# Sheaf phase of a four-layer graph network: closed-form orthogonal frames, full-width VectorE operations, ScalarE filling them

## What was changed

It makes these edits.

- The frame is computed another way. The first two columns of the triangular matrix and two further vectors, which are orthogonal to both, written out in closed form, make two pairs of columns (`basis`, dimension 2 is the pair). In each pair only one Gram-Schmidt step is needed, and both pairs go through it in the same operations. The third and fourth column are stored in the other order, so `ORDER` = (0, 1, 3, 2).
- All operations are over all 64 matrices or 32 tiles at once. Most are `do`, so the next one waits for it.
- The second bias comes into `pp` by one matmul of a row of ones with `brow` (384 columns). ACT copies `entries` out of PSUM by five operations (`entries_out`) into `low` and `basis`. DVE waits for `filled` and PE for it before `pp` is written again. ACT waits for `used`, after which `basis` is free.
- The lengths are inverted before the root: DVE makes `inverse`, ACT its root `rn`, and the columns are scaled before the frames are multiplied. `dis` of the source is multiplied into the table row instead, which makes a row 96 numbers (384 bytes) in place of 100 (400 bytes). The tiles `gnorm`, `rnorm`, `coef` go.
- `along` of the next block moves from before the messages to between `sized` and the wait for the root.

```diff
-WS = 2 * H16 + F + 4
+WS = 2 * H16 + F
...
-            dve.tensor_copy(src_tab[:, :, 0:2 * H16 + F], out[:, :, 0:2 * H16 + F])
+            dve.tensor_copy(src_tab[:, :, 0:2 * H16], out[:, :, 0:2 * H16])
+            dve.tensor_tensor(src_tab[:, :, 2 * H16:WS], out[:, :, 2 * H16:WS], keep["dis"][:, :].rearrange("p (c o) -> p c o", o=1).to_broadcast([P, NC, F]), ALU.mult)
...
+        low = ph.sb("low", [P, MT, 6])
+        basis = ph.sb("basis", [P, MT, 2, 2, 4])
+        prod = ph.sb("prod", [P, MT, 2, 2, 4])
+        dots, ratio = ph.sb("dots", [P, MT, 2, 2]), ph.sb("ratio", [P, MT, 2])
+        inverse, rn = ph.sb("inverse", [P, MT, 2, 2]), ph.sb("rn", [P, MT, 2, 2])
+        cross, two = ph.sb("cross", [P, MT, 2]), ph.sb("two", [P, MT])
+        shift, straight = ph.sb("shift", [P, MT, 2, 4]), ph.sb("straight", [P, MT, 2, 4])
...
+            def messages(n, u, s, between=lambda: None):
+                dve.wait_ge(filled, n * 5 + 5)
...
+                s.mark(dve.tensor_tensor(cross[:, :, :], low[:, :, 0:6:5], low[:, :, 3:4].to_broadcast([P, MT, 2]), ALU.mult))
+                s.do(dve.tensor_tensor(two[:, :], low[:, :, 4], low[:, :, 0], ALU.mult))
+                s.mark(dve.tensor_tensor(basis[:, :, 1, 1, 0], cross[:, :, 0], low[:, :, 1], ALU.subtract))
+                s.do(dve.tensor_tensor(basis[:, :, 1, 0, 1], cross[:, :, 1], low[:, :, 4], ALU.subtract))
+                s.mark(dve.tensor_tensor(two[:, :], two[:, :], low[:, :, 2], ALU.subtract))
+                s.do(dve.tensor_tensor(cross[:, :, 0], low[:, :, 5], basis[:, :, 1, 1, 0], ALU.mult))
+                s.do(dve.tensor_tensor(basis[:, :, 1, 0, 0], two[:, :], cross[:, :, 0], ALU.subtract))
+                s.do(dve.tensor_tensor(prod[:, :, :, :, :].rearrange("p m k u r -> p (m k) u r"), columns,
+                                       columns[:, :, 0:1, :].to_broadcast([P, 2 * MT, 2, 4]), ALU.mult))
+                s.do(dve.tensor_reduce(flat_dots, prod[:, :, :, :, :].rearrange("p m k u r -> p (m k) u r"), AX.X, ALU.add))
+                s.do(dve.reciprocal(inverse[:, :, :, 0], dots[:, :, :, 0]))
+                s.do(dve.tensor_tensor(ratio[:, :, :], dots[:, :, :, 1], inverse[:, :, :, 0], ALU.mult))
...
+                s.do(dve.tensor_tensor(shift[:, :, :, :], straight[:, :, :, :], straight[:, :, :, :], ALU.mult))
+                s.do(dve.tensor_reduce(dots[:, :, :, 1], shift[:, :, :, :], AX.X, ALU.add))
+                s.do(dve.reciprocal(inverse[:, :, :, 1], dots[:, :, :, 1]))
                 dve.sem_inc(sized, 1)
...
+                between()
                 dve.wait_ge(rooted, n + 1)
...
+                dve.sem_inc(used, 1)
+                both = q[:, :, :, :, :].rearrange("p (t v) k u r -> p t v (k u r)", v=2)
+                ORDER = (0, 1, 3, 2)
+                for a in range(4):
+                    at = 4 * ORDER[a]
+                    s.mark(dve.tensor_tensor(
+                        gprod[:, :, a, :].rearrange("p t (b k) -> p t b k", k=4),
...
+                dve.wait_ge(dv, s.base + s.n)
+                s.do(dve.tensor_reduce(g[:, :, :], gprod[:, :, :, :].rearrange("p t a (b k) -> p t (a b) k", k=4), AX.X, ALU.add))
...
+                for k in range(4):
+                    b = ORDER[k]
+                    s.do(dve.tensor_tensor(
+                        t4 if k else m4,
...
+                    if k:
+                        s.do(dve.tensor_tensor(msg[:, :, :], msg[:, :, :], term[:, :, :], ALU.add))
                 dve.sem_inc(messaged, 1)
...
+                pe.matmul(pp[:, 0:SB * 48], ones[:, :], brow[:, :], start=True, stop=False)
                 for i in range(SB):
-                    ins = pe.matmul(pp[:, 48 * i:48 * i + 48], hz[:, i, :], w2[:, :], start=True, stop=True)
+                    ins = pe.matmul(pp[:, 48 * i:48 * i + 48], hz[:, i, :], w2[:, :], start=False, stop=(i == SB - 1))
...
-                act.activation(norm[:, :, :], dot[:, :, :, 0], ACT.Sqrt).then_inc(rooted, 1)
+                act.activation(rn[:, :, :, :], inverse[:, :, :, :], ACT.Sqrt).then_inc(rooted, 1)
+
+            def entries_out(n):
+                act.wait_ge(parred, n + 1)
+                if not is_block(n, 0):
+                    act.wait_ge(used, n)
+                act.activation(low[:, :, :], entries, ACT.Copy).then_inc(filled, 1)
+                act.activation(basis[:, :, 0, 0, 1:4], entries[:, :, 0:3], ACT.Copy).then_inc(filled, 1)
+                act.activation(basis[:, :, 0, 1, 2:4], entries[:, :, 3:5], ACT.Copy).then_inc(filled, 1)
+                act.activation(basis[:, :, 1, 1, 1], entries[:, :, 3], ACT.Copy, scale=-1.0).then_inc(filled, 1)
+                act.activation(basis[:, :, 1, 0, 2], entries[:, :, 5], ACT.Copy, scale=-1.0).then_inc(filled, 1)
```

More of the change, by code:

```diff
@@ L1547, in _ @@
             dve.wait_ge(ready, 1)
-            dve.memset(q[:, :, 0, 0], 1.0)
-            for k in range(1, 4):
-                dve.memset(tri[:, :, k, k], 1.0)
+            for pair, uw, r in ((0, 0, 0), (0, 1, 1), (1, 0, 3), (1, 1, 2)):
+                dve.memset(basis[:, :, pair, uw, r], 1.0)
+            dve.wait_ge(loaded, 16 * 17)
+            dve.tensor_copy(brow[:, :].rearrange("p (m k) -> p m k", k=6),
+                            bias2[0:1, :].rearrange("p (o k) -> p o k", o=1).to_broadcast([1, SB * 8, 6]))
             dve.tensor_copy(got_s[0][:, 0:NC, :], keep["src_tab"][:, :, :])
@@ L1648, in messages @@
-                each(lambda z: dve.tensor_tensor(
-                    tiles(gn, z), tiles(lengths, z)[:, :, 1, :].rearrange("p t (a o) -> p t a o", o=1).to_broadcast([P, HT, 4, 4]),
-                    tiles(lengths, z)[:, :, 0:1, :].to_broadcast([P, HT, 4, 4]), ALU.mult))
-                each(lambda z: dve.tensor_tensor(tiles(g, z), tiles(g, z), tiles(gnorm, z), ALU.mult))
+                s.mark(dve.tensor_tensor(done[:, :, 0, :], columns[:, :, 0, :], flat_rn[:, :, 0:1].to_broadcast([P, 2 * MT, 4]), ALU.mult))
@@ L1676, in body, with between @@
                     stage(n + 1, u)
-                if not is_block(n, HB):
-                    along(n + 1, 1 - u, it + (1 - u))
+                def between():
+                    if not is_block(n, HB):
+                        along(n + 1, 1 - u, it + (1 - u))
                 s = Steps(dve, dv, n * PER + 1)
-                messages(n, u, s)
+                messages(n, u, s, between)
                 assert s.n == PER
```

113 lines of the change are left out of this document (26 added, 87 removed).

## The program it belongs to

```
def _householder(params):                 # six numbers -> one 4x4 frame
    A = zeros(4, 4); A[tril_indices(4, -1)] = params; A += eye(4)
    Q, R = qr(A)
    return Q * sign(diagonal(R))
xi, xj = xf[col], xf[row]                 # features of destination and source, 64 each
Fve = _householder(mlp(concat(xi, xj)))   # mlp: 128 -> 16 -> 6
Fue = _householder(mlp(concat(xj, xi)))
msg = einsum('eka,ekb,ebh->eah', Fve, Fue, xj.reshape(-1, 4, 16))
msg = msg * (dis[col] * dis[row])[:, None, None]
agg = segment_sum(msg, col)
```

## The kernel as it stood

| | us |
|---|---|
| median of 3 runs | 4943.42 (4940.89 to 4959.58) |
| the profiled execution's own time | 4941.37 |
| its span, first to last instruction | 4939.5 |
| sheaf phase, from the first gather (3087.6) to the last scan (about 4523.5) | 1436 |
| DVE busy in the whole span | 3470.0 (70%) |
| POOL busy in the whole span | 2046.0 (41%) |

### Its profile

How to read it: one execution, slowest core, us unless ns; L and a number is a source line. 1 busy time by engine, 2 the same in 40 slices (tenths; PEclk the granted TensorE clock), 3 DMA queues, 4 the chain that set the end, 5 groups by cost and what they waited for, 6 DMA issues and landing times. The chain is left out here.

```text
span 4939.5 us, 56195 instructions
## 1 busy us (share of the span) xinstructions
PE 2591.1 (52%) x16530; PEld 1772.0 (36%) x16530; DVE 3470.0 (70%) x6103; ACT 1250.0 (25%) x1762; POOL 2046.0 (41%) x1835
## 2 busy tenths in 40 slices
PE   1055555555534777797996983223322233321476
PEld 1033333333312445464664661222222222221355
DVE  9466676676423887565565663899888888886796
ACT  0011111111102676353452540000110001100484
POOL 4577777777730221000000002766666666662000
PEclk9966777776656899898998995555666555665698
DMA  5156665556513885342332421553345434431242
GB/s 172 36 148 156 157 155 149 147 149 154 116 23 134 316 323 218 131 155 80 143 143 80 162 84 26 99 100 81 78 89 98 82 80 81 86 68 28 92 168 72
DMA packets 737657, 600.13 MB, mean 121 GB/s; under 512 B 485855, under 2 KB 676412, under 8 KB 714076
## 3 DMA queue, kind: packets, MB, share of 16 engines
q1 hardware_dynamic: 462650, 390.00, 27.4%
q0 software_dynamic: 64032, 143.31, 10.8%
q10 hardware_dynamic: 210882, 65.62, 5.4%
HBM read 398.48 MB, written 200.25 MB: 121 GB/s over the span
## 5 line engine op out<-in xcount | busy, mean ns | idle before, releaser
L1529 POOL DMA_INDIRECT sh_got_s<-sheaf_src,sh_st_src x800 | 945.2, 1181 | 441.2 <-issue 238.0
L485 POOL DMA_INDIRECT ms_got_s<-table_src,ms_st_src x800 | 851.2, 1064 | 320.2 <-issue 312.7
L1041 DVE CUSTOM_DVE_ANT_0 c_xs<-c_pa,c_logs 128x1024 f32<-128x1024 f32 (+1 forms) x400 | 379.2, 967 | 194.9 <-PE c_pa L1148 115.4
L1711 PE MATMUL sh_pz<-ident,sh_zin 128*128 128x128 f32 x416 | 96.7, 426 | 773.1 <-ACT sh_zin L1763 716.9
L126 POOL DMA_INDIRECT spread<-dst_tab,first_idx x25 | 24.3, 971 | 1130.0 <-DVEq L100 1122.7
L985 PE MATMUL c_pa<-c_esT,c_v 128*64 128x128 f32 (+1 forms) x5000 | 399.8, 286 | 85.1 <-DVE c_esT L1055 57.7
L1711 PEld LDWEIGHTS sh_pz<-ident,sh_zin 128*128 128x128 f32 x416 | 90.0, 328 | 808.7 <-ACT sh_zin L1763 751.2
L967 PE MATMUL c_pa<-ident,c_xs 128*128 128x128 f32 x2500 | 369.5, 286 | 0.0
L1148 PE MATMUL c_pa<-c_kT,c_q_st 64*128 64x512 f32 (+1 forms) x800 | 343.8, 551 | 43.2 <-DVE c_peaks L1041 27.5
L985 PEld LDWEIGHTS c_pa<-c_esT,c_v 128*64 128x64 f32 (+1 forms) x5000 | 278.0, 138 | 223.6 <-issue 119.7
L1011 ACT ACTIVATE c_xs<-c_xs,c_neg 128x1536 f32<-128x1536 f32 x200 | 317.8, 1589 | 58.0 <-DVE c_neg L1050 57.7
(11 more groups left out here) (362 smaller groups left out, 5863.7 us busy)
## 6 DMA issues: line engine op xcount, KB each, us to landing
c_logs<-logs SPq DMA_DIRECT2D x75, 1562.5 KB, 6.4
prefix<-ms_sums SPq DMA_DIRECT2D x44, 1792.0 KB
logs<-c_logs SPq DMA_DIRECT2D x25, 1562.5 KB, 7.0
at_logs<-logs SPq DMA_DIRECT2D x25, 1562.5 KB, 6.6
sh_seq<-in_dst_seq SPq DMA_DIRECT2D x100, 256.2 KB
runs<-ms_out_t ACTq DMA_DIRECT2D x200, 128.0 KB
sums<-sh_out_t ACTq DMA_DIRECT2D x100, 256.0 KB
ms_seq<-in_dst_seq SPq DMA_DIRECT2D x200, 64.1 KB
```

The source lines that it names most:

```text
L485: pool.indirect_dma_start(got_s[u][:, i, q, :], None, dram["table_src"], bass.IndirectOffsetOnAxis(st_src[u][:, i, q:q + 1].bitcast(U32), ...
L1041: dve.tensor_tensor_reduce(xs[:, lo:lo + m], scores(b, lo, m), logs[:, lo:lo + m], 1.0, -3e38, ALU.add, ALU.max, self.peaks[:, b:b + 1]).t ...
L1529: pool.indirect_dma_start(got_s[u][:, 4 * i + k, :], None, dram["sheaf_src"], bass.IndirectOffsetOnAxis(st_src[u][:, i, k:k + 1].bitcast(U ...
```

## Measured

The edit saved 0.53% of the run time.

The changed kernel takes 4923.51 us (median of 6 runs, 4920.48 to 4931.0). The kernel before takes 4949.68 us (6 runs, 4940.89 to 4959.58). The ratio is 0.9947, 95% interval 0.9935 to 0.996: faster by 26 us (0.5%), where 45 were forecast. The profiled execution took 4924.09, its span is 4922.3.

A forecast was written before the change was run, and what follows sets the result against it. A two-block circle of gather, PE, scans and messages (110.7 us) bounds the kernel. At -1.75 us a block, 23 blocks give -40, block 25 -6, start +1: -45 from 4941.4, said as 4897; range 4865 to 4940.

The forecast's parts named there:

- Messages -6.0: DVE's messages without `along`: 37.7 us fall to 31.7, saving 6.0 us.
- Bias matmul +0.5: PE's new bias matmul between gather and scans: estimated at 0.7 or 0.4 us, taken as 0.5 on the circle.
- `pp` on the circle: PE's 16 `pp` instructions between gather and scans: 1.99 us in the block on the circle, 3.65 in the other.
- Gather +2.3: POOL's 32 transfers beside DVE: replayed by the port-holding rule, 52.8 and 48.8 us; taken as +2.3, bounds 0 and +5.
- One sign of being wrong: POOL's gather: the forecast is wrong if a transfer under the wide operations takes over 3 us.
- Circle: Two blocks through gather, PE, scans and messages, 110.7 us before: -6.0 + 0.5 + 2.3 = -3.2 us; 108 us expected.
- Start +1: Blocks 0 and 1, bounded by the first two gathers, already running: +1 us.
- Last block -6: Block 25 has no next gather, so all 6 us saved in its messages count: -6 us.
- The cover of ACT's copies: ACT's five copies, 1 to 3 us, run during DVE's four scans: no cost; uncovered, 2 us in two blocks.
- Eaten: Rival: waited-for steps cost 0.30 us, or the gather loses 5 us more; time 4930 to 4942, chance 0.15.
- A gather that doesn't grow: Case between forecast and the much faster rival: POOL's gather keeps its length, 23 x -2.75 - 6, time 4872.
- Starved: Rival: 2048-wide operations pass the port straight on, 7 more transfers fall behind the messages; +60 us, 5000, chance 0.08.

The follow-up runs named there:

- the first experiment: Changed kernel with PE's bias matmul issued ahead of PE's waits for spread values, source part and hidden layer; 4895.47 us, ratio 0.9884.
- the first four experiments: Changed kernel with: bias matmul early, 0.9884; `along` before messages, 0.9927; POOL freed before the last addition, 0.9912; early matmul, early POOL release and later `brow` copy, 0.9848.
- the kernel with the products first: Changed kernel with early bias matmul and later `brow` copy, all four gathered-row products made before the additions and POOL freed between them; 4840.11 us, ratio 0.9772.
- halved wide operations: Changed kernel with only its seven 2048-element message operations split into 14 of 1024, each waited for; 4834.4 us, ratio 0.9753.
- the closed form in halves: Changed kernel with every DVE step of the messages issued for two interleaved halves, so none waits for the one just ahead; 5027.38 us, ratio 1.0148.
- early release: Changed kernel with POOL let go one 2048-wide addition (2.33 us) ahead of the end of the messages; 4908.68 us, ratio 0.9912.

## Afterwards

### Why the prediction was right and wrong

The time lay in the range and the sign was right, but it lay above the 4865 to 4918 that had the chance of 0.72, and 19 us of the gain forecast are missing. Two terms of the sum failed. PE's part of the circle, put at +0.5 us, was +2.9 on the mean. It was offset almost wholly by a gather that didn't grow, where +2.3 was put, so the circle's -2.9 us beside the forecast -3.2 is luck. And the last block, put at -6 us, was +14.6, which is about as much as the whole miss.

- **Messages -6.0.** Right. From the scan's start to the end of the messages 44.05 us passed where the terms say 6.06 + 6.05 + 31.7 = 43.8. The wide starts are 2.32 apart (3776.23, 3778.55). The 0.193 us for a waited-for step held. The list of the prediction adds up to 31.5 as printed, not to 31.3, which the 31.7 taken covers. By what the Trainium skill (VectorE: DVE Perf Modes, section "The DRAIN you can't avoid") says of semaphores, which I weighed, the messages would have been 29 us; the trace decides against it.
- **Bias matmul +0.5.** This step failed, and the first experiment shows it. I read "x4" of rows 8 as four matmuls of 512 columns. The line issues two of them, so the profile records two instructions for each of these fp32 matmuls (L1687 issues one matmul and shows x2). One of 512 columns then takes 1.89 us and one of 384 should take 1.4. It took 1.64. I had halved this once more because `pp` is fast in the bounding block of rows 4.
- **`pp` on the circle.** I took 1.99 us for granted. After the change 17 of 26 blocks show the slow 3.65 us, before 11 of 26. Behind the long gathers of blocks 9 to 24 it is slow in 7 of 8 after and in 1 of 8 before. There gather's end to the end of `pp` grew by 2.9 us on the mean, from 9.94 to 12.88, where 0.5 was put: 1.64 at the slow level is the matmul and the rest goes with `pp`. The first experiment took it back to 10.5, and the kernel gained 28 us.
- **Gather +2.3.** The mechanism was right where it mattered: one transfer for each 2048-wide operation, let through at its gap, 2.02 us each. The size was off. Long gathers are 50.5 us, as before, and the short ones fell from 43.8 to 41.9 where the replay said 48.8. Its stops ahead of the scans, 4 and 15 us, are really 1.3 and 19.7, so a short gather has more quiet time. This was worth 2.3 us a circle in my favour and hid nearly all of the error on PE. One sign of being wrong was met by a hair: the first transfer under the wide operations takes 3.04 us (3773.97), where I had said over 3. It asks 0.06 us after the first of them starts and waits for the whole of it, which is the rule of the replay and not another.
- **Circle.** 107.5 forecast, 109.4 in the one shown: -1.3 gather, +3.05 entries, +0.2 messages. The prediction's 110.7 is one of the shorter circles of the kernel before. Over blocks 9 to 24 a circle fell by 2.9 us, from 111.7 to 108.9: -5.8 from the scans to the end of the messages, +2.9 entries, nothing on the gather.
- **Start +1.** It is +1.8 from the phase's first instruction to the end of messages 1 (120.4 for 118.6). The first gather is 1.3 us earlier in that count, so it isn't the cause; with the matmul ahead of PE's waits the 120.4 fall to 117.3. The other 5.15 of the 7 us lie ahead of the phase and are no effect of the change.
- **Last block -6.** This step failed too. Block 25 has no next gather, as the prediction says, but the scans ahead of it wait for its own gather. That stop is short only as long as the long blocks are the even ones, and after the change they are the odd ones. Block 25's gather ends at 4450.46, the scans stop 20.7 us for it, and the block takes 58.83 us and not 44.23: +14.6. The other 23 blocks gave -35.1 us (1280.33 to 1245.24) for the -40 forecast. In the kernels of the first four experiments, too, the odd blocks are the long ones, and block 25 takes 54 to 60 us. In the kernel with the products first and in the one with halved wide operations it takes 40 and 42. What decides it is not known.
- **Behind the end of messages 25** the changed kernel is 3.7 us shorter (4939.5 - 4516.97 against 4922.3 - 4503.47). This stretch is 418.8 to 425.0 us in all the kernels, so it says nothing.
- **The cover of ACT's copies** held: five copies in 1.2 us, from 3743.05, ahead of the scans. So did that of the root.
- **The sum of the traces:** +5.15 ahead of the phase, +1.8 start, -35.1 blocks 2 to 24, +14.6 block 25, -3.7 behind it: -17.2 us. The profiled execution of before was 8 us faster than its median, which makes up the rest of the 26.
- **Rivals.** "Eaten" named the waited-for steps or a longer gather. About half of the 6 us was eaten, but on PE. "A gather that doesn't grow" came true, and did not give its 4872. "Starved" was given its condition rightly (the port passed on past boundaries), and the closed form in halves shows it. But I had looked for it at long, waited-for operations, where the gap is what prevents it.

What stays open: why `pp` runs slow more often. In the stretch of after it is at a granted clock of 0.50 (1.2 GHz), in before at 0.97 (2.4 GHz). First after, then before:

```profile
3804.00:3809.00 5.00, 5.00 (x20) 3.92 (x20) 0.00 (x0) 0.03 (x1) 3.78 (x5) 0.50 0.20 39
```

```profile
3748.30:3750.30 2.00, 1.97 (x17) 1.97 (x18) 0.00 (x0) 0.00 (x0) 1.68 (x2) 0.97 0.23 51
```

PE had stood still for 27.24 us ahead of `pz` in the first and for 36.24 in the second, and for 27.43 ahead of the fast `pp` of the first experiment, so the length of the stop doesn't decide it. The kernel with the early matmul has 12 of 26 blocks slow. But those with the matmul in the changed kernel's place have 12 (early release), 13 (`along` first), 10 (halved wide operations) and 17 (halves without waits), so it is not the matmul's place alone, and the part of each gain that goes with `pp` can't be put down to the edit. Open too is why the gapless operations of the kernel before let transfers through at their boundaries while those of the closed form in halves, of equal width, let none through at thirteen. Nor is it shown which part of a boundary does it.

### What to carry to other kernels

Where POOL gathers beside VectorE operations that read two SBUF tiles, look at the transfers' lengths in the timeline, and cut the operations to the rhythm of a transfer with a wait between them: seven more waits a block, 27 us of DVE in all, went with 5 to 6 us less a circle here, and with 89 us in all, of which 17 are block 25 and some PE's. A saving on an engine counts only through the circle, so each new instruction that lands on another engine's part of that circle, even one whose inputs are there long before, belongs ahead of that engine's wait. Before a duration is divided by a count of the profile, hold the count against the code. Where two kinds of blocks alternate, look at which kind the last one is. And before a start is compared between two traces, look for the first instruction whose time already differs.

### What the runs showed of the hardware

- Transfers of 128 rows by POOL take 0.94 us and follow each other by 1.25. Under fp32 operations with two SBUF inputs they took 0.95 (1024 elements, waited for), 2.02 (2048, waited for) and, one in each gather, 16.59 us (fourteen of 1024 without waits), for the same number of elements. In the kernel before, 1.97 us under operations of 1024 elements without waits.
- A VectorE step that waits for the one before costs 1.26 us for 1024 elements, 2.33 for 2048, against 1.136 for 1024 without a wait.
- A matmul with one row of contraction, 384 columns in fp32, took 0.90 to 1.64 us between the clock's levels; sixteen recorded ones of 48 columns 1.99 or 3.65.
- Small ScalarE copies out of PSUM, 384 to 64 elements, start 0.1 to 0.4 us apart, though each shows 0.29 to 0.49.
